# Quantized cross attention product and gated FFN on one core: the first loads are reordered and moved between ScalarE's and SyncE's DMA queues

## The edit

The four scale and zero point loads go from ScalarE's queue to the head of SyncE's. SyncE's queue then loads x tiles 0 and 1, granules 4 to 7 and the three gains, and after that only turns tiles, until tile 7 is turned. ScalarE's queue loads granules 0 to 3 and x tiles 2 to 4 at its start, and x tiles 5 to 7 and granules 8 to 23 between its own operations. ScalarE quantizes granules 4 to 15 later against the centering of the tiles, and converts the first half of KW ahead of chunk 3. On TensorE the column sum of chunk 0 comes ahead of every product, six tiles of chunk 0 ahead of chunk 1's first, and a single run of 60 keep_warm matmuls takes the place of 110, 85 and 40. VectorE centers, rounds and takes in an order to match.

```diff
--- before.py
+++ after.py
@@ -172,8 +172,8 @@
         half = MT // 2
-        first_groups = [(0, 0), (0, 1), (1, 0), (1, 1), (0, 2), (1, 2), (0, 3), (1, 3), (0, 4), (0, 5), (1, 4),
-                        (0, 6), (1, 5), (0, 7), (1, 6), (1, 7)]
+        first_groups = [(0, 0), (0, 1), (0, 2), (0, 3), (0, 4), (0, 5), (1, 0), (0, 6), (1, 1), (0, 7),
+                        (1, 2), (1, 3), (1, 4), (1, 5), (1, 6), (1, 7)]
         def g1(b, c, m):
@@ -280,32 +280,16 @@
                     .then_inc(xt_turned[q % 2], 16)
+            for i, t in ((S1, x1_scale), (S2, x2_scale), (Z1, x1_zp), (Z2, x2_zp)):
+                sp.dma_start(pc(i), t.rearrange("(a b) -> a b", a=1).broadcast_to([P, 1])).then_inc(scale_in, 16)
             load_x(0)
-
-            sp.wait_ge(scale_in, 16 * 4)
             load_x(1)
+            for g in range(4, NG):
+                load_ctx(g)
             for i, t in ((GA, g_attn), (GF, g_ffn), (KS, kw_scale)):
                 sp.dma_start(pc(i), t.rearrange("(a b) -> a b", a=1).broadcast_to([P, 1])).then_inc(gain_in, 16)
-            for g in range(4, 8):
-                load_ctx(g)
-            turn_tile(0)
-            load_ctx(8)
-            load_ctx(9)
-            load_x(2)
-            load_ctx(10)
-            turn_tile(1)
-            for g in range(11, 16):
-                load_ctx(g)
-            load_x(3)
-
-            for L in (2, 3, 4):
+            for L in range(MT):
                 turn_tile(L)
-            load_ctx(16)
-            load_ctx(17)
-            for L in (5, 6, 7):
-                turn_tile(L)
-                load_ctx(2 * L + 8)
-                load_ctx(2 * L + 9)
             for g in range(24, 28):
                 load_ctx(g)
             load_kw(0)
@@ -476,11 +460,22 @@
         @block.scalar
         def _(act):
-            for i, t in ((S1, x1_scale), (S2, x2_scale), (Z1, x1_zp), (Z2, x2_zp)):
-                act.dma_start(pc(i), t.rearrange("(a b) -> a b", a=1).broadcast_to([P, 1])).then_inc(scale_in, 16)
-            for g in range(4):
-                act.dma_start(stage[:, g], ctx_t[0, :, g * GK:(g + 1) * GK, 0:W]).then_inc(ctx_arrived[g], 16)
-
+            def load_first(g):
+
+                if g >= ROUND:
+                    act.wait_ge(c_scaled, g - ROUND + 1)
+                c, j = divmod(g, NG)
+                arrived = far_arrived[g % ROUND - NEAR] if in_far(g) else ctx_arrived[g % NEAR]
+                act.dma_start(staged(g), ctx_t[0, :, j * GK:(j + 1) * GK, c * W:(c + 1) * W]).then_inc(arrived, 16)
+
+            def load_x(m):
+
+                act.dma_start(X[:, m, :], x_t[0, m]).then_inc(x_first[m], 16)
+
+            for g in range(NEAR):
+                load_first(g)
+            for m in range(2, 5):
+                load_x(m)
             act.wait_ge(scale_in, 16 * 4)
             act.wait_ge(recip_ready, 1)
@@ -572,29 +567,36 @@
                     nc.scalar.activation(KW[:, t, :], kw_u8[:, t, :], ACT.Copy, scale=kw_factor(t),
                                          saturate=False).then_inc(kw_ready, 1)
-            def load_x(m):
-
-                act.dma_start(X[:, m, :], x_t[0, m]).then_inc(x_first[m], 16)
-
-
-            scale(0, 1, 2, 3, 4)
+            scale(0, 1, 2, 3)
+            load_x(5)
             act.wait_ge(gain_in, 16 * 3)
             nc.scalar.activation(par[:, TA:TF + 1], par[:, GA:GF + 1], ACT.Tanh).then_inc(tanh_ready, 1)
             act.wait_ge(center_ready, 1)
             tile_center(0)
-            scale(5, 6, 7, 8)
+            load_x(6)
+            scale(4, 5)
             tile_center(1)
-            scale(9, 10, 11, 12, 13, 14, 15)
-            load_x(4)
+            load_x(7)
+            scale(6, 7)
+            load_first(8)
+            load_first(9)
             tile_center(2)
-            load_x(5)
-            load_x(6)
-            load_x(7)
-            for L in range(3, MT):
+            for g in (10, 11, 12, 13):
+                load_first(g)
+            tile_center(3)
+            load_first(14)
+            load_first(15)
+            tile_center(4)
+            for L in range(5, MT):
+                scale(2 * L - 2, 2 * L - 1)
                 tile_center(L)
+            scale(14, 15)
+            for g in range(16, 2 * ROUND):
+                load_first(g)
             scale(*range(16, 28))
+            convert_kw(*range(0, 8))
             quantized(3)
-            convert_kw(*range(0, KT - 4))
+            convert_kw(*range(8, KT - 4))
             for q in range(NC):
                 hi(0, 0, q, 0)
                 convert_kw(KT - 4 + q)
@@ -701,21 +703,18 @@
-            WARM = {(0, 1): 85, (1, 0): 40}
-
             def keep_warm(n):
                 for _ in range(n):
                     nc.tensor.matmul(corr[:, NC - 1, 0:P], ones[:, :], ones[:, :], start=True, stop=True)
-            pe.wait_ge(*a2(4))
-            keep_warm(110)
+            pe.wait_ge(*a2(6))
+            keep_warm(60)
+            column_sums(0)
             for c, m in first_groups:
-                if (c, m) in WARM:
-                    keep_warm(WARM[c, m])
                 product1(0, c, m)
-                if (c, m) in ((1, half - 1), (1, MT - 1)):
-                    column_sums(0 if m < half else 1)
+                if (c, m) == (1, 0):
+                    column_sums(1)
             for b in range(B):
                 for c in range(2 if b == 0 else 0, NC):
                     for m in range(MT):
@@ -969,36 +968,35 @@
             stats_of(0)
             centers()
-            centered(0, 1, 2, 3)
+            centered(0, 1)
             tile_round(0)
             stats_of(1)
-            centered(4, 5, 6, 7)
+            centered(2, 3)
             tile_round(1)
-            centered(8, 9)
+            centered(4)
             stats_of(2)
+            centered(5)
             gains()
-            for L in range(2):
-                row_beta(L, L, L)
-            centered(10, 11)
             tile_round(2)
-            centered(12, 13, 14, 15)
-            row_beta(2, 2, 0)
+            row_beta(0, 0, 0)
+            centered(6)
             stats_of(3)
-            stats_of(4)
-            take1(0, 0, 0)
-            take1(0, 0, 1)
-
-            taken = {3: 1, 4: 2, 5: 2, 6: 1, 7: 0}
-            done = 2
+            centered(7)
+
+            taken = {3: 1, 4: 1, 5: 1, 6: 1, 7: 1}
+            done = 0
             for L in range(3, MT):
+                if L + 1 < MT:
+                    stats_of(L + 1)
                 tile_round(L)
-                if L + 2 < MT:
-                    stats_of(L + 2)
-                if L > 3:
-                    row_beta(L - 1, L - 1, (L - 1) % 2)
+                row_beta(L - 2, L - 2, L % 2)
+                if L >= 5:
+                    centered(2 * L - 2, 2 * L - 1)
                 for c, m in first_groups[done:done + taken[L]]:
                     take1(0, c, m)
                 done += taken[L]
+            centered(14, 15)
+            row_beta(6, 6, 0)
             row_beta(7, 7, 1)
             for c, m in first_groups[done:]:
                 take1(0, c, m)
```

## The computation

```python
def fake_quant(x, s, z):
    return (jnp.clip(jnp.round(x / s + z), 0.0, 255.0) - z) * s

h = x + jnp.tanh(g_xattn) * jnp.matmul(fake_quant(layernorm(x), x1_scale, x1_zp),
                                       fake_quant(ctx, x2_scale, x2_zp))
n = layernorm(h)
n_ei = concatenate([n[..., :1638], -4.0 * n[..., 1638:]], axis=-1)
out = h + jnp.tanh(g_ffn) * scale * einsum('bsi,if->bsf', n_ei, ffn_kernel)
```

## The kernel as it stood

| what | value |
|---|---|
| time, median of 3 runs | 738.36 us |
| profiled execution: its own time / span of its trace | 738.03 us / 736.2 us |
| TensorE busy (matmul) | 699.1 us, 95% of the span |
| VectorE / ScalarE busy | 365.8 us (50%) / 239.8 us (33%) |
| mean granted TensorE clock | 0.988 |
| chain of waits, shares | TensorE 91%, DMA 6% |
| TensorE idle ahead of its first matmul, waiting for VectorE's granules | 18.3 us |
| TensorE idle ahead of L670, waiting for transposes | 13.1 us, the longest 10.8 us |

### Profiler output for the unedited kernel

One profiled execution on the slowest core, in us unless ns is written; L12 is line 12 of the kernel. 1 busy time (PEld: TensorE's weight loads), 2 busy tenths in 40 slices (PEclk: granted clock), 3 DMA queues, 4 the chain that ended last, 5 costly groups with the idle time before them and its releaser, 6 DMA issues.

```text
span 736.2 us, 9194 instructions
## 1 busy us (share of the span) xinstructions
PE 699.1 (95%) x3411; PEld 323.4 (44%) x3411; DVE 365.8 (50%) x662; ACT 239.8 (33%) x266; POOL 55.4 (8%) x171
## 2 busy tenths in 40 slices
PE   0885999999999999999999999999999999999997
PEld 0642444444444444444444444444444444444443
DVE  3568443966554655655323566767432432432201
ACT  3642629945641443442104284401111101101000
POOL 1113000010110110110000000000010110110000
PEclk9996999999999999999999999999999999999999
DMA  7899879005583965966542463004242232232311
GB/s 284 256 336 233 211 280 327 16 1 86 143 215 101 226 163 127 222 164 170 122 136 85 102 229 115 1 0 69 47 108 48 74 105 45 78 103 39 88 57 58
DMA packets 126917, 96.98 MB, mean 132 GB/s; under 512 B 104224, under 2 KB 104224, under 8 KB 122912
## 3 DMA queue, kind: packets, MB, share of 16 engines
q1 hardware_dynamic: 124640, 90.20, 45.5%
q10 hardware_dynamic: 2240, 6.29, 2.3%
HBM read 54.53 MB, written 16.78 MB: 97 GB/s over the span
## 4 chain that ended last, share of the span: by engine, by line
PE 91%; DMA 6%; SPq 1%; ACT 1%; ACTq 0%; issue 0%; DVE 0%
PE Y L697 60%; PE Y L670 28%; DMA KW<-in_ctx 2%; PE corr L686 2%; DMA A1T<-XT 2%; DMA stage<-in_ctx 1%; DMA par<-in_L_xattn_x_zp 1%; SPq L251 0%; ACT XT L540 0%; SPq L264 0%; ACTq L577 0%; ACTq L480 0%; SPq L288 0%; ACT cq L501 0%; ACT XT L501 0%
## 5 line engine op out<-in xcount | busy, mean ns | idle before, releaser
L697 PE MATMUL Y<-KW,XT 128*128 128x512 fp8e4 x2048 | 443.3, 379 | 0.0
L697 PEld LDWEIGHTS Y<-KW,XT 128*128 128x128 f16 x2048 | 197.9, 98 | 238.0
L670 PE MATMUL Y<-A,A1T 128*128 128x512 bf16 x1024 | 227.6, 384 | 15.1 <-DMA A1T<-XT 13.1
L670 PEld LDWEIGHTS Y<-A,A1T 128*128 128x128 bf16 x1024 | 100.6, 99 | 139.6 <-issue 17.0
L926 DVE SCALAR_TENSOR_TENSOR X<-Y,par,X 128x512 f32<-128x512 f32 (+1 forms) x64 | 48.0, 750 | 207.2 <-PE Y L697 207.2
L565 ACT ACTIVATE hl<-X,w 128x512 f16<-128x512 f32 (+1 forms) x64 | 51.7, 809 | 230.3 <-DMA XT<-hl 143.0
L794 DVE BATCH_NORM_STATS2 bn<-X 128x6 f32<-128x512 f32 (+1 forms) x128 | 78.9, 678 | 2.0 <-issue 1.6
L919 DVE SCALAR_TENSOR_TENSOR X<-Y,par,X 128x512 f32<-128x512 f32 x64 | 47.3, 744 | 43.5 <-PE Y L670 43.5
L941 DVE TENSOR_TENSOR hl<-xn,hl 128x512 f16<-128x512 f32 x64 | 44.3, 692 | 44.4 <-ACT hl L565 42.9
L551 ACT ACTIVATE a<-uq,par 128x512 bf16<-128x512 uint8 x32 | 23.0, 720 | 129.1 <-DVE uq L827 123.8
L501 ACT ACTIVATE cq<-stage,par 128x1024 uint8<-128x1024 f32 x44 | 52.1, 1226 | 12.9 <-DVE A L861 11.3
(11 more groups left out here) (51 smaller groups left out, 167.5 us busy)
## 6 DMA issues: line engine op xcount, KB each, us to landing
stage<-in_ctx SPq DMA_DIRECT2D x44, 512.0 KB, 5.9
out<-X SPq DMA_DIRECT2D x15, 1024.0 KB, 4.5
X<-in_x SPq DMA_DIRECT2D x12, 1024.0 KB, 6.7
KW<-in_ctx SPq DMA_DIRECT2D x16, 512.0 KB, 5.7
X<-in_x ACTq DMA_DIRECT2D x4, 1024.0 KB, 9.6
KW<-in_L_ffn_kernel SPq DMA_DIRECT2D x2, 2048.0 KB, 11.4
stage<-in_ctx ACTq DMA_DIRECT2D x4, 512.0 KB, 8.2
XT<-hl SPq DMA_TRANSPOSE x64, 3.2
```

The source lines that it names most:

```text
L670: last = nc.tensor.matmul(Y[y % 4][:, :], A1T[:, t, m, :], A2[:, C % 2, t, :], start=(t == 0), stop=(t == KT - 1))
L697: last = nc.tensor.matmul(Y[q % 4][:, :], XT[:, p, t // UK, h, t % UK, :], KW[:, t, q * W:(q + 1) * W], start=(t == 0 and h == 0), stop=(t ...
```

## Measured

Slower: a run takes 1.5% more time than it did.

The changed kernel takes 749.07 us (median of 4 runs, 747.22 to 749.88) against 738.3 us before: a ratio of 1.0148, 95% interval 1.0122 to 1.0175. It is slower by about 11 us. The forecast was 732.5 us with a range of 724 to 740 us.

The account below looks back on a forecast made before the run. TensorE bounds the kernel from its gap-free start: gate near 73 us, (1, 0) near 74, plus 34.5 gives 108.5, up to 2.6 more, against 115; 4 to 6.5 us gained. Forecast 732.5 us, range 724 to 740.

Parts of the forecast that it names:

- point 5: Transposes of x tiles ahead of group (1, 0): at 4.6 us they stay ahead of VectorE's list.
- point 4: Waits added to VectorE's list of some 52 us: about 10 us, for late gains and the first take.
- TensorE runs without a gap once it has its tiles, so the end moves with that moment: TensorE bounds the kernel only from 64.3 us on; the end moves with its gap-free start and the work left then.
- Group (1, 0), the first of chunk 1, waits for granule 15, which VectorE centers last: At chunk 1's start, VectorE's list sets the new gate, since granules 14 and 15 are centered behind tile 7; near 73 us.
- VectorE's list starts at about 10 us: VectorE's centerings, statistics, roundings and takes ahead of (1, 0): some 52 us of work from about 10 us on.
- After (1, 0), nine groups and a column sum take 34.5 us: TensorE's rest of chunk 1: (1, 0) ends near 74 us, then 34.5 us of work, ending at 108.5 us.
- The further 2.6 us: TensorE's work after (1, 0): up to 2.6 us more if it is slow again after idling.
- The strongest way to the other side: Transposes and late gains stretch each tile's turn by a microsecond or more; gate past 82 us, kernel at 742 us.
- Chunk 2's and KW's loads still come before their use: Later loads of chunk 2 and KW come later, but still ahead of their use; no time was added.

## Review

### Why the prediction was wrong

The forecast was 732.5 us, some 6 us faster; the kernel took 749.07 us, 10.8 us slower than the 738.3 us before. The step that failed worst was the assumption that transposes land in 4.6 us and stay ahead of VectorE (point 5): tile 2's took 17.8 us. The next was the 10 us allowed for waits (point 4): the late gains alone cost ScalarE 14.5 us. The main cause is the DMA side of the change, in two parts that overlap:

- **Loads beside transposes.** The changed kernel issues the loads of chunk 1, and later of chunk 2, from ScalarE's queue between its centerings, which is when SyncE's queue turns the tiles. Tile 2's transpose then took 17.8 us to land, in place of some 4 to 5 us with no load beside it, and ScalarE waited 17.4 us for two transposes, TensorE 8.4 us for one. ScalarE has two places for centered tiles, so a late transpose of tile 2 holds up tile 4 and, behind it, chunk 1's granules. With chunk 1's loads cut to a sixteenth (chunk 1's product is then of other data) and the gains as late as before, that transpose took 5.2 us and the kernel 740.15 us, 8.9 us less.
- **Late gains.** They queue behind 4 MB on SyncE's queue, landed at 34.4 us in place of 17.8 us, and kept ScalarE idle for 14.5 us ahead of tile 0. With the three gain loads moved ahead of the tiles alone, the kernel took 741.57 us, 7.5 us less.

With both removed it took 737.45 us, a ratio of 1.0001 (0.9991 to 1.0011) to the kernel before. So these two account for the whole loss of the change. Removed together they give 11.6 us and not 16.4 us, the sum of what each gives alone.

Point by point:

1. *TensorE runs without a gap once it has its tiles, so the end moves with that moment.* Right, nearly. The column sum of chunk 2 started 10.3 us later (132.28 against 122.02 us) and the span grew by 11.8 us. Some 1.4 us more are lost near 433 us, where TensorE waits for VectorE at the turn to batch 1; a wait of 1.0 to 1.4 us stands at that turn in the changed kernel and in all six variants of it, and not in the kernel before. Its cause was not tried and stays open.

2. *Group (1, 0), the first of chunk 1, waits for granule 15, which VectorE centers last.* Right as a mechanism: in the changed kernel it ended at 89.2 us, its last two waits being for VectorE. The work behind it was forecast well too: a rounding took 1.35 us and three pieces of statistics 1.86 us, as before.

3. *VectorE's list starts at about 10 us.* Wrong. Tile 0 was put behind four small loads on one queue and beside 5 MB on the other, and VectorE began its statistics at 15.6 us; with the gains moved ahead of it too, at 20.5 us. The transfer had taken 6.1 us in the kernel before, where it was issued first. With tile 0 at the head of a queue, the gains early and chunk 1's loads cut, VectorE began at 9.5 us and the kernel took 734.98 us, 2.5 us less than without tile 0 first; by the ratios to the kernel before, 0.9980 and 1.0001, it is 1.5 us.

4. *Some 10 us of waits are to be added to VectorE's list, for late gains and the first take of a product.* The mechanism was named and mis-sized. The list was to be done near 73 us. In the changed kernel it centered granule 15 at 87.8 us, some 15 us late: 5.6 us of that is the late start, and ScalarE's 14.5 us for the gains alone exceeds the whole allowance. The last gain's 15.0 us to landing was only half of the delay; the other was its issue, 12 us for three loads of 0.5 KB, with 4 MB issued ahead of them on the queue.

5. *Transposes at 4.6 us stay ahead of VectorE.* This is the step that failed worst. 4.6 us was the median of eight, and the kernel before had one of 13.6 us, issued just behind 4 MB of loads, ahead of the longest TensorE wait in its trace (10.8 us). In the trace of before, that one alone:

```profile
L264 SPq DMA_TRANSPOSE A1T<-XT x1: 8732/8732/8732, 50.7 to 50.7; - x1
...
  PE Y L670: 10.8, 1
...
DMA to landing us min/median/max: 13.6/13.6/13.6
```

The median hid the one transpose that set the moment from which TensorE runs without a gap. In the changed kernel four of the eight took 11.1 us or more. With the gains early and tile 0 first in both runs, the loads whole against the loads cut took 739.27 against 734.98 us, so loads beside transposes, those of chunk 1 and at tile 7 those of chunk 2, cost 4.3 us even in the best arrangement tried. That loads on ScalarE's queue slow the transposes on SyncE's, which held nothing but transposes by then, fits what the Trainium skill says of DMAs in general ("DMA: Bandwidth & Descriptors", section "Issuing engines are not separate DMA queues"): they "will ultimately run on the same 16 DMA engines and interleave with each other, regardless of the engine that started them". The trace agrees: 17.8 us with ScalarE's loads beside it, 4.2 us for the transposes of tiles 4 and 5, with none.

6. *After (1, 0), nine groups and a column sum take 34.5 us.* It was 36.4 us, from 89.0 to 125.4 us. 1.6 us of the 1.9 us over it are one more wait, until 101.2 us, ahead of the product of tile 7: its transpose, issued at 85.5 us, took 15.6 us to land beside the loads of chunk 2. Where those loads came later it took 4.4 us, and the wait was gone. The further 2.6 us, for TensorE being slow again after idling, were not needed here: from 88 us on its mean granted clock was 1.00. It was slow ahead of the end of (1, 0) instead, at a mean of 0.69 from 60 to 68 us and 0.74 from 68 to 78 us, behind the 8.4 us wait, and what ended (1, 0) even so was VectorE's granule 15.

7. *The strongest way to the other side* was named with its mechanism, slower transposes and late gains with a gate (the moment at which granule 15 lets group (1, 0) end) past 82 us, and priced at 742 us. The gate came at 89 us. The price assumed a microsecond or more for each tile; the trace gives 13 us more for tile 2 alone (17.8 us in place of 4.2 to 4.5 us).

8. *Chunk 2's and KW's loads still come before their use.* Right as far as their own use goes: from 101.2 us on TensorE shows no wait until the second batch. But on their way chunk 2's loads slowed tile 7's transpose (point 6).

What the new order of the work gives once these costs are out is small: with the gains early, chunk 1's loads cut and tile 0 first the kernel took 734.98 us against 736.48 us for the kernel before, a ratio of 0.9980 (0.9968 to 0.9993), a third of a per cent at most. That run leaves out 3.75 MB of loads, so it doesn't show that a whole kernel reaches this. The best whole kernel tried, with the gains early and tile 0 first, took 739.27 us, ratio 1.0039 (1.0024 to 1.0055).

### What to carry to other kernels

Read a transpose's time to landing one by one, with the loads in flight beside it, and price it in a plan by the one that will have loads beside it; the median of a mixed set says little. Moving loads to another engine's queue did not keep them out of a transpose's way here; having none in flight did, whether they were cut or only issued later. A tiny load that an engine waits for goes ahead of the large ones on its queue, since it paid here for what lay ahead of it, in the issue as well as in the transfer. But the tile with which the longest list begins goes ahead of it still, or at the head of another queue: with the gains alone moved ahead of tile 0, VectorE began 4.9 us later.

### What the runs showed of the hardware

- In the changed kernel a load of 0.5 KB took up to 6.5 us to issue on SyncE's queue while 4 MB issued ahead of it on that queue were on their way, and 0.4 us before the change. A transpose's issue took 1.3 to 2.1 us with nothing beside it, up to 10.0 us with loads beside it in the changed kernel, and 15.8 us for tile 0's where tile 0 was loaded first, with granules 5 to 7 still on their way.
- A transposed tile landed 4.2 to 4.5 us after issue with nothing beside it and up to 22.8 us after with loads beside it. In the stretch from 50 to 68 us the changed kernel, with transposes and loads together, moved 213 GB/s at a DMA share that the profile gives as 1.15, where from 20 to 30 us, with loads alone, it had moved 406 GB/s:

```profile
50.00:68.00 18.00, 9.58 (x46) 4.23 (x44) 12.40 (x27) 2.23 (x3) 7.18 (x17) 0.86 1.15 213
```

```profile
20.00:30.00 10.00, 0.00 (x0) 0.00 (x0) 7.18 (x12) 0.00 (x0) 3.07 (x8) 1.00 1.02 406
```

  The columns are the stretch, its length, busy us (and instructions) of TensorE, its weight loads, VectorE, ScalarE and GpSimd, the granted clock, the DMA share and GB/s.
- Holding two x tiles back by some 7 to 9 us did not bring the four granules on the other queue any earlier: they landed 21.7 to 26.2 us after issue, in place of 21.8 to 26.1 us. Why is open.
